# GAT layers in spans: softmax and mixing placed beside the gather, gathered rows held in a ring in SBUF

## What was changed

Both loops of a GAT round become one loop of 121 steps, written out in full. Step g gathers and rates group g, and mixes group g - 17. A span is 13 groups; when its logits are there, its softmax runs over four steps, with the maximum and the sum of the node that is open at the span's end carried into the next span, and the accumulator's column of that node is rescaled. Gathered rows stay in a ring of 25 slots; nothing is stored to DRAM and loaded back. The transposed one-hot is made by ScalarE from a row of numbers that a DMA spreads over all partitions, not by a transpose. TensorE adds the source row (by a product with the identity) and the spread destination row in PSUM. The leaky relu is split: two columns more per table row (260 in place of 256 in all) hold 0.2 times the row's product with att, and VectorE computes max(z, 0) times 0.8 att, sums it, and adds those columns. The multiplication by alpha moves from GpSimd to VectorE, all one-hots of the mixing to ScalarE. The masks of the softmax are made once, in another layout. The softmax's other pieces have their old arithmetic, on rows of 104 x 128.

```diff
@@ -34,6 +34,15 @@
 GC = D // GHEADS
 BIG = 1e30
 LN_EPS = 1e-5
+SLOPE = 0.2
+GW = D + GHEADS
+SPAN = 13
+NSPAN = NG // SPAN
+ST = SPAN * G
+SR = GHEADS * ST
+LAG = SPAN + 4
+RING = 25
+AHEAD = 8
 FAR = 1 << 20
...
-        xs_table = [dram(f"xs_table{i}", (NPAD, D)) for i in range(2)]
-        xd_table = [dram(f"xd_table{i}", (NPAD, D)) for i in range(2)]
+        xs_table = [dram(f"xs_table{i}", (NPAD, GW)) for i in range(2)]
+        xd_table = [dram(f"xd_table{i}", (NPAD, GW)) for i in range(2)]
         agg_table = [dram(f"agg_table{k}", (NPAD + P, D)) for k in range(G)]
-        edge_rows = [dram(f"edge_rows{i}", (NG, P, G * D)) for i in range(2)]
-
-
-        rowspace = sb("rowspace", [P, 3 * GHEADS * QUARTERS * P])
...
+        ring = [buf[:, j * G * GW:(j + 1) * G * GW].rearrange("p (k f) -> p k f", k=G)
+                for buf, room in ((nodebuf[:, NPAD:], 18), (rowbuf, 7)) for j in range(room)]
...
@@ -434,39 +475,26 @@
                 turns(sp, step)
 
             def gat(n, t):
-                ns, mix = a_gat[n], a_mix[n]
+                ns = a_gat[n]
                 store_tables(t)
-                for s in range(SLOTS):
-                    fetch_idx(ns, 0, s)
+                def fetch_rel(g):
+                    s = g % SLOTS
+                    reached(sp, ns.hotT_squared, g - SLOTS + 1)
+                    sp.dma_start(rel_along[s][:, :, :].rearrange("p k n -> p (k n)"),
+                                 rel_table[g * (G * P):(g + 1) * (G * P)].rearrange("(o e) -> o e", o=1)
+                                 .to_broadcast([P, G * P])).then_inc(ns.rel_landed[s].sem, 16)
+                for g in range(SLOTS):
+                    fetch_rel(g)
                 tables_in_dram(sp, t)
-
-                def step(i, s):
...
+                for g in range(NG):
+                    s = g % SLOTS
+                    firsts = load_firsts(SP, g)
+                    reached(sp, ns.z_ready, g - SLOTS + 1)
+                    for k in range(G):
+                        sp.dma_start(wide_window[s][:, k, :], xd_table[n][bass.ds(firsts[k], P), :]).then_inc(ns.window_landed[s].sem, 16)
+                    if g + SLOTS < NG:
+                        fetch_rel(g + SLOTS)
 
...
             def gat(n, t):
-                ns, mix = a_gat[n], a_mix[n]
+                ns = a_gat[n]
                 tables_in_dram(pool, t)
-
-                def step(i, s):
...
+                for g in range(NG):
+                    slot = ring[g % RING]
+                    reached(pool, ns.msg_ready, g - RING + 1)
+                    reached(pool, ns.z_ready, g - AHEAD + 1)
+                    for k in range(G):
+                        pool.indirect_dma_start(
+                            out=slot[:, k, :], out_offset=None, in_=xs_table[n][:, :],
+                            in_offset=bass.IndirectOffsetOnAxis(ap=src_idx[:, G * g + k:G * g + k + 1], axis=0)
+                            ).then_inc(ns.rows_landed[g % AHEAD].sem, 16)
...
             def gat(n):
-                ns = a_gat[n]
-
...
+                ns, sm = a_gat[n], n_sm[n]
+                nc.scalar.activation(acc[:, 0, :], ones[:, 0:1].to_broadcast([P, NPAD]), ACT.Copy, scale=0.0).then_inc(s_zeroed, 1)
+                def square_along(g):
+                    act.wait_ge(ns.rel_landed[g % SLOTS].sem, ns.rel_landed[g % SLOTS].base + 16 * (g // SLOTS + 1))
+                    reached(act, ns.z_ready, g - 1)
+                    nc.scalar.activation(hotT[g % 2][:, :, :], rel_along[g % SLOTS][:, :, :], ACT.Square, bias=lane[:, :],
+                                         scale=-1.0).then_inc(ns.hotT_squared.sem, 1)
+                def hotT_of(g):
+                    act.wait_ge(ns.hotT_squared.sem, ns.hotT_squared.base + g + 1)
+                    nc.scalar.activation(hotT[g % 2][:, :, :], hotT[g % 2][:, :, :], ACT.Relu, bias=ones[:, 0:1],
+                                         scale=-1.0).then_inc(ns.hotT_ready.sem, 1)
+                def span_tops(c):
+                    act.wait_ge(sm.shifted.sem, sm.shifted.base + c + 1)
+                    nc.scalar.activation(shifted, shifted, ACT.Exp).then_inc(sm.exp_ready.sem, 1)
+                    if c > 0:
+                        act.wait_ge(sm.gap_ready.sem, sm.gap_ready.base + c)
+                        nc.scalar.activation(gap[:, :], gap[:, :], ACT.Exp).then_inc(sm.gap_exp.sem, 1)
+                def span_alphas(c):
+                    act.wait_ge(sm.alpha_up.sem, sm.alpha_up.base + c + 1)
+                    reached(act, ns.msg_ready, SPAN * (c - 1))
+                    nc.scalar.copy(alpha[c % 2][:, :], psT[0][:, 256:256 + SR]).then_inc(sm.alpha_ready.sem, 1)
+                for g in range(2):
+                    square_along(g)
+                    hotT_of(g)
+                for step in range(NG + LAG):
+                    m = step + 1 - LAG
+                    if step + 2 < NG:
+                        square_along(step + 2)
+                    if 0 <= m < NG:
+                        squares(ns, dst_rel_of, G, *divmod(m, SLOTS))
+                    if step + 2 < NG:
+                        hotT_of(step + 2)
+                    if 0 <= m < NG:
+                        hot_from_squares(ns, G, *divmod(m, SLOTS))
+                    if span_at(step, 2) is not None:
+                        span_tops(span_at(step, 2))
+                    if span_at(step, 4) is not None:
+                        span_alphas(span_at(step, 4))
 
             def root(dst, var, ready, done, n):
                 act.wait_ge(ready.sem, ready.base + n)
...
+            def attention_columns():
+                dve.wait_ge(s_wts, 16 * len(weight_loads))
+                for l in range(2):
+                    for at in (0, GW):
+                        link(V.tensor_tensor(leaky[0][:, 0, :], Wsd[l][:, at:at + D], att[l][:, :], ALU.mult))
+                        link(V.tensor_reduce(Wsd[l][:, at + D:at + GW], leaky[0][:, 0, :].rearrange("p (h c) -> p h c", c=GC), AX.X, ALU.add))
+                        V.tensor_scalar(Wsd[l][:, at + D:at + GW], Wsd[l][:, at + D:at + GW], SLOPE, None, ALU.mult)
+                    link(V.tensor_scalar(att[l][:, :], att[l][:, :], 1.0 - SLOPE, None, ALU.mult))
...
-                def weigh(i, s):
-                    g, par = SLOTS * i + s, s % 2
...
+                def rate(g):
+                    dve.wait_ge(ns.z_ready.sem, ns.z_ready.base + g + 1)
+                    V.scalar_tensor_tensor(leaky[g % 2][:, :, :], psZ[g % 2][:, :, 0:D], 0.0,
+                                           att[n][:, :].unsqueeze(1).to_broadcast([P, G, D]),
+                                           ALU.max, ALU.mult).then_inc(ns.rated.sem, 1)
+                def reduce(g):
+                    dve.wait_ge(ns.rated.sem, ns.rated.base + g + 1)
+                    V.tensor_reduce(raw[g % 2][:, :, 0:GHEADS], leaky[g % 2][:, :, :].rearrange("p k (h c) -> p k h c", c=GC),
+                                    AX.X, ALU.add).then_inc(ns.summed.sem, 1)
+                def logit(g):
+                    c, j = divmod(g, SPAN)
+                    dve.wait_ge(ns.summed.sem, ns.summed.base + g + 1)
+                    V.tensor_tensor(logits[c % 2][:, :].rearrange("p (h j) -> p j h", h=GHEADS)[:, G * j:G * (j + 1), :],
+                                    raw[g % 2][:, :, 0:GHEADS], psZ[g % 2][:, :, D:GW], ALU.add).then_inc(ns.logit_ready.sem, 1)
+                def weigh(m):
+                    c, j = divmod(m, SPAN)
+                    if j == 0:
+                        dve.wait_ge(sm.alpha_ready.sem, sm.alpha_ready.base + c + 1)
+                    reached(dve, ns.sums_ready, m - 1)
+                    V.tensor_tensor(msg[m % 2][:, :, :].rearrange("p k (h c) -> p k h c", c=GC),
+                                    ring[m % RING][:, :, 0:D].rearrange("p k (h c) -> p k h c", c=GC),
+                                    alpha[c % 2][:, :].rearrange("p (h j) -> p j h", h=GHEADS)[:, G * j:G * (j + 1), :]
+                                    .unsqueeze(3).to_broadcast([P, G, GHEADS, GC]), ALU.mult).then_inc(ns.msg_ready.sem, 1)
+                def adder(m):
+                    if not 0 <= m < NG:
+                        return lambda k: None
+                    firsts = load_firsts(DVE, m)
+                    def add(k):
+                        if k == 0:
+                            dve.wait_ge(ns.sums_ready.sem, ns.sums_ready.base + m + 1)
+                            if m % SPAN == 0 and m:
+                                dve.wait_ge(sm.rescaled.sem, sm.rescaled.base + m // SPAN)
+                        reached(dve, ns.acc_written, G * m + k)
+                        d = acc[:, 0, bass.ds(firsts[k], P)]
+                        V.tensor_tensor(d, d, psQ[m % 2][:, k * P:(k + 1) * P], ALU.add).then_inc(ns.acc_written.sem, 1)
+                    return add
...
+                def shift_by_tops(c):
+                    dve.wait_ge(sm.carries_down.sem, sm.carries_down.base + c + 1)
```

(185 more changed lines are left out.)

340 lines of the change are left out of this document (112 added, 228 removed).

## What the kernel has to compute

```python
def _gatv2_layer(x, src, dst, Wl, Wr, att, bias):
    xs = (x @ Wl).reshape(n, HEADS, HID)
    xd = (x @ Wr).reshape(n, HEADS, HID)
    e = jax.nn.leaky_relu(xs[src] + xd[dst], NEG_SLOPE)      # slope 0.2
    logits = jnp.einsum('ehc,hc->eh', e, att)
    m = jax.ops.segment_max(logits, dst, num_segments=n)
    alpha = jnp.exp(logits - m[dst])
    denom = jax.ops.segment_sum(alpha, dst, num_segments=n)
    alpha = alpha / (denom[dst] + SOFTMAX_EPS)
    msg = alpha[:, :, None] * xs[src]
    out = jax.ops.segment_sum(msg, dst, num_segments=n)
    return out.reshape(n, HEADS * HID) + bias
```

## Baseline

| what | value |
|---|---|
| median of 3 runs | 3834.97 us (3824.41 to 3847.22) |
| profiled execution, its own time | 3838.02 us |
| its span | 3835.8 us |
| PE busy | 2477.8 us (65%) |
| DVE busy | 2124.9 us (55%) |
| ACT busy | 1434.1 us (37%) |
| POOL busy | 2552.2 us (67%) |
| mean granted TensorE clock | 0.713 |
| gathers of the GAT rounds (line 512, xs_table), first and last start | 1629.2 and 2956.4 us |

### One profiled run, no edit

How to read it: one execution, slowest core, us unless ns; L and a number is a source line. 1 busy time by engine, 2 the same in 40 slices (tenths; PEclk the granted TensorE clock), 3 DMA queues, 4 the chain that set the end, 5 groups by cost and what they waited for, 6 DMA issues and landing times.

```text
span 3835.8 us, 66458 instructions
## 1 busy us (share of the span) xinstructions
PE 2477.8 (65%) x13454; PEld 2063.7 (54%) x13454; DVE 2124.9 (55%) x5564; ACT 1434.1 (37%) x3390; POOL 2552.2 (67%) x2317
## 2 busy tenths in 40 slices
PE   3666666647777778766666466666665575777777
PEld 3555555535666666544444355444444463666666
DVE  2222222224676664456666676466666875777774
ACT  2232233214665552311111277111111693666662
POOL 4888888853777771077777456677776473777771
PEclk8555555558999996855555588555555797999996
DMA  9666666653555551155555354555554363555551
GB/s 208 103 104 106 104 103 105 106 100 111 156 153 152 152 153 31 35 155 151 154 152 152 104 144 130 155 153 152 151 152 139 102 172 101 157 156 156 155 157 42
DMA packets 615384, 501.02 MB, mean 131 GB/s; under 512 B 141447, under 2 KB 507541, under 8 KB 614805
## 3 DMA queue, kind: packets, MB, share of 16 engines
q1 hardware_dynamic: 488853, 309.29, 28.1%
q0 software_dynamic: 126464, 190.97, 23.6%
HBM read 392.49 MB, written 106.59 MB: 130 GB/s over the span
## 4 chain that ended last, share of the span: by engine, by line
POOL 22%; issue 15%; DVE 7%; PE 6%; DMA 5%; DVEq 2%; ACT 1%; SPq 1%; POOLq 0%; ACTq 0%
POOL rowbuf L512 21%; PE psA L1219 3%; DMA rowbuf<-xs_table,idx 3%; DVE nodebuf L854 2%; DMA rowbuf<-kv_table,idx 1%; DVEq L277 1%; PE psQ L1355 1%; DVE prod L960 1%; DVE nodebuf L860 1%; POOL nodebuf L533 1%; PE psA L1317 0%; DVE msg L932 0%; DVE hot L864 0%; PE psA L1378 0%; DVEq L854 0%
## 5 line engine op out<-in xcount | busy, mean ns | idle before, releaser
L1201 PE MATMUL psQ<-winbuf,hotT 128*128 128x128 f32 x4160 | 850.0, 368 | 463.4 <-ACT hotT L620 397.9
L512 POOL DMA_INDIRECT rowbuf<-xs_table,idx x832 | 825.9, 993 | 376.0 <-issue 242.3
L1201 PEld LDWEIGHTS psQ<-winbuf,hotT 128*128 128x128 f32 x4160 | 731.2, 265 | 627.7 <-issue 358.9
L512 POOL DMA_INDIRECT rowbuf<-kv_table,idx x832 | 806.9, 970 | 324.7 <-issue 240.8
L620 ACT COPY hotT<-psT 128x512 f32<-128x512 f32 x520 | 304.8, 586 | 1776.2 <-PE psT L1191 1762.7
L525 POOL DMA_INDIRECT agg_table<-rowbuf,place x416 | 658.5, 1583 | 170.5 <-issue 119.1
L1219 PE MATMUL psA<-hot,msg 128*128 128x128 f32 x3328 | 594.1, 292 | 190.1 <-DVE msg L932 131.1
L1191 PE MATMUL psT<-ident,hot 128*128 128x128 f32 x2080 | 465.7, 366 | 258.1 <-DVE hot L842 255.4
L1219 PEld LDWEIGHTS psA<-hot,msg 128*128 128x128 f32 x3328 | 465.8, 196 | 265.8 <-DVE nodebuf L860 127.5
L1191 PEld LDWEIGHTS psT<-ident,hot 128*128 128x128 f32 x2080 | 338.2, 189 | 318.4 <-issue 223.4
L591 ACT ACTIVATE hot<-iota,dst_rel 128x128 f32<-128x128 f32 x1456 | 465.7, 388 | 56.2 <-PE psA L1219 54.1
(11 more groups left out here) (190 smaller groups left out, 2578.7 us busy)
## 6 DMA issues: line engine op xcount, KB each, us to landing
winbuf<-q_table SPq DMA_DIRECT2D x832, 64.0 KB
winbuf<-xd_table SPq DMA_DIRECT2D x832, 64.0 KB
edge_rows<-rowbuf SPq DMA_DIRECT2D x208, 256.0 KB, 2.0
rowbuf<-edge_rows SPq DMA_DIRECT2D x208, 256.0 KB, 2.8
nodebuf<-in_src SPq DMA_DIRECT2D x104, 256.0 KB, 3.6
winbuf<-in_x SPq DMA_DIRECT2D x416, 64.0 KB
rowbuf<-kv_table,idx POOLq DMA_INDIRECT x832
rowbuf<-xs_table,idx POOLq DMA_INDIRECT x832
```

Source lines behind the costliest of these rows:

```text
L512: pool.indirect_dma_start(out=rows[s][:, k * width:(k + 1) * width], out_offset=None, in_=table, in_offset=bass.IndirectOffsetOnAxis(ap=id ...
L1201: last = mm(psQ[par][:, k * D:(k + 1) * D], hotT[par][:, k, :], window[s][:, k, :], start=True, stop=True)
```

## Measured

The kernel now needs 8.1% less time.

The changed kernel takes 3529.74 us (median of 4 runs, 3523.55 to 3533.27) against 3841.09 us before (4 runs): a ratio of 0.9193, 95% interval 0.9156 to 0.923. Faster, by 311 us.

The account below looks back on a forecast made before the run. GpSimd's issue was to bound the gather at about 5.2 us a group. Moving softmax and mixing beside it gains about 150 us a round, 300 in two, less 10 us for TensorE: 3545 us, 8 in 10 between 3480 and 3650.

Parts of the forecast that it names:

- GpSimd's issue sets the pace of the gather and keeps it: In each GAT gather, GpSimd's indirect DMA issue paces before and after the change, about 5.2 us a group.
- Softmax and mixing take 196 us behind each gather: After each GAT gather, the softmax alone and then 104 mixing groups bound by ScalarE take some 196 us a round.
- The tail takes 45 us: After a round's last group, about 18 ScalarE steps at 1.85 us, 33 us, plus a guessed 12 us of open softmax.
- TensorE costs 10 us: In the gather, TensorE's matmuls grow from 8 to about 12 a group, 5.2 us at clock 0.50; 10 us added back.
- the strongest way to the slower side: In the gather: clock stays 0.50, PSUM buffers chain three engines, 7.5 us a group, kernel about 4,025 us; slower 0.06.
- The gather stays as it was: In each GAT round, the change leaves the 416 indirect DMAs, and the pace with them, unchanged.

## Review

### Why the prediction was right, and where a step of it was off

The main cause of the 311 us is the place of the mixing and the softmax. Between the last logits of a round and pairnorm stood 207 and 208 us of them, and 52 us are left, 155 and 156 us less. About 10 us of this are lost again around these stretches, above all from pairnorm to the first gather of round two, 41.8 us instead of 34.7, for a cause that was not looked for; gathers 15 us shorter make up for it. Two runs show the main cause: the changed kernel with the mixing put back behind the gather took 3917.5 us, and the old kernel without its store of rows to DRAM and their reload took 3835.61 us against 3841.11. By themselves neither the ring on chip nor the sum on TensorE brought the time; the ring is what lets the rows wait 17 groups for their alpha.

*GpSimd's issue sets the pace of the gather and keeps it.* Right. The forecast was about 5.2 us a group; the gathers of the changed kernel took 529.0 and 533.2 us for 104 groups, 5.1 us each, with TensorE, VectorE and ScalarE doing the mixing in the room they had.

*Softmax and mixing take 196 us behind each gather.* It was 207.3 us. The forecast counted up to the last sum and left out the joining of the four accumulators, in which GpSimd takes 10.2 us ahead of pairnorm. The change drops it, so the gain was larger by that.

*The tail takes 45 us: 18 steps of 1.85 us set by ScalarE, and 12 us of softmax.* This is the step that failed, in its engine and its size. The tail took 52.1 us, and VectorE set it at 2.28 us a step, back to back; ScalarE needed 1.93 us and waited. Eighteen steps of 2.28 us are 41 us, which leaves 11 us for the softmax in the open, near the guess of 12. I took the adds of four tiles at their old rate, 0.88 us for four, and so did not ask about VectorE. They take 1.54 us now: the old kernel had an accumulator for each tile of a group, the new one has one, and in its code each add waits for the count of the add before it. With spans of 8 groups instead of 13, five steps fewer, the tail fell by 12.0 us, as VectorE's step wants. That the waits make the adds slower is argued from the code and the two timelines; no run took them away, or gave the adds separate accumulators again.

The two misses nearly cancel, which is luck: 196 minus 45 is 151 us a round, 207 minus 52 is 155. That 3545 us lies so near 3529.74 rests in part on this.

*TensorE costs 10 us.* It cost nothing that can be seen. The granted clock in the gather rose from 0.50 of full speed, the level of 1.2 GHz, to 0.84, between that and the level of 2.4 GHz, as its matmuls rose from 1208 in 520 us to 2134 in 510, and it still waited for gathered rows. With all of TensorE's new work but without the multiplication by alpha the gathers took 520.1 and 519.7 us; without softmax and mixing 518.9 in both rounds. This also shuts the strongest way to the slower side that I gave, a chain of 7.5 us a group at clock 0.50 (whose loss, at 2.3 us for each of 208 groups, would be 478 us rather than the 490 stated).

*The gather stays as it was.* It became shorter, from 538 to 529 and 533 us, which the forecast did not have. Nearly all of it is in the indirect DMA's own time, whose mean over a round fell from 0.992 and 0.993 us to 0.970 and 0.981. The cause is the same in both kernels: a VectorE instruction with two operands in SBUF that is running as GpSimd begins an indirect DMA. Before, on the timelines of GpSimd and of VectorE:

```profile
2154.36 0.94 POOL L512 DMA_INDIRECT rowbuf<-xs_table,idx  x1 [0.30 <-issue]
2155.61 1.07 POOL L512 DMA_INDIRECT rowbuf<-xs_table,idx  x1 [0.30 <-issue]
2156.99 1.02 POOL L512 DMA_INDIRECT rowbuf<-xs_table,idx  x1 [0.30 <-issue]
2158.31 0.95 POOL L512 DMA_INDIRECT rowbuf<-xs_table,idx  x1 [0.30 <-issue]
```

```profile
2154.57 0.69 DVE L960 TENSOR_TENSOR prod<-rowbuf,psQ 128x512 f32<-128x512 f32 x1 [1.75 <-DMA rowbuf<-xs_table,idx]
2155.18 0.68 DVE L842 TENSOR_TENSOR hot<-iota,dst_rel 128x512 f32<-128x512 f32 x1
...
2156.50 0.69 DVE L949 TENSOR_TENSOR msg<-leaky,att 128x512 f32<-128x512 f32 x1
```

Undisturbed, an indirect DMA takes 0.94 us, as the first of these does, beside an addition whose second operand lies in PSUM. The second begins while the one-hot comparison runs, whose two operands lie in SBUF and which ends at 2155.86 us; it ends 0.82 us after that, at 2156.68, and takes 1.07 us. The third begins while the multiplication by att runs, which ends at 2157.19 us; it too ends 0.82 us after that, and takes 1.02 us. Of the 375 indirect DMAs of the old kernel's two gathers that took more than 0.98 us, 374 ended 0.81 to 0.83 us after such an instruction, 199 of them after the multiplication and 173 after the comparison. Where such an instruction began only after the DMA's first 0.2 us, the mean stayed at 0.945 us. In the new kernel ScalarE makes the one-hots and the multiplication by att takes its other operand from PSUM; 89 DMAs are longer than 0.98 us, and 71 of them end 0.82 us after the multiplication by alpha. With that one left out, 11 are that long, and the gathers fell to 520 us. The price is small, 0.02 to 0.05 us a DMA on average, because many DMAs meet no such instruction as they begin, and the others wait only for what is left of its 0.69 us.

### What to carry to other kernels

Where one engine paces a long stage and others idle in it, move the next stage's work there, even in a form that is slower by itself: here a mixing of 2.28 us a group in place of 1.4 won 311 us, because 86 of its 104 groups stand beside the gather. Price the open tail by each engine's own step, and look again at an operation whose buffers or waits change, as its old rate may have rested on them. Cutting the span from 13 to 8 groups then took another 12 us off a round's tail and cost nothing in the gather.

### What the runs showed of the hardware that was not expected

GpSimd's indirect DMA of 128 rows takes 0.944 us beside a VectorE that multiplies and adds from PSUM. Where VectorE is in the middle of an instruction with two SBUF operands as the DMA begins, the DMA ends 0.82 us after that instruction (so did 374 of the old kernel's 375 DMAs above 0.98 us). In the changed kernel this made 0.976 us on average and up to 1.65, which made gathers of 416 such DMAs 529 and 533 us long instead of 519. It is not the multiplication as such: a one-hot comparison of two SBUF operands did the same in the old kernel. Rows of 520 bytes instead of 512 made no difference: undisturbed, the mean was 0.946 us in the new kernel without its mixing against 0.945 in the old.
